# Causal attention with its query blocks in the order third, fourth, second, first

## The diff under test

The causal attention gets another order of its query blocks: third, fourth, second, first (`[2, 3, 1, 0]`) where it was fourth, third, second, first. `Plan` derives the rest from that: the operands come as k0, q2, k1, k2, k3, q3, q1, q0 (before: k0, q3, k1, k2, k3, q2, q1, q0), and the first pack has 24 maxima between the operands where it had 32.

```diff
                 small_head_stage(core, "a1", AT, w, None, cs, arrived, KS, QS, V, place, kbias, AT, True,
-                                 forward[::-1], 0, None, None,
+                                 [2, 3, 1, 0], 0, None, None,
                                  lambda sp: sp.dma_start(d1.table[:, :], a["table4"]).then_inc(d1.table_in, 16))
```

## What the kernel has to compute

```python
h = _layernorm(x, ln_w, ln_b)                 # then a causal convolution of 3 taps
q, k, v = jnp.split(hc @ attn_w, 3, axis=-1)  # 16 heads of 8
q = q * cos + _rotate_half(q) * sin
k = k * cos + _rotate_half(k) * sin
scores = jnp.einsum('bqhd,bkhd->bhqk', q, k) / jnp.sqrt(jnp.float32(D))
scores = jnp.where(causal, scores, jnp.float32(-1e+30))
p = jax.nn.softmax(scores, axis=-1)
y = jnp.einsum('bhqk,bkhd->bqhd', p, v).reshape(B, T, C)
return y @ proj_w
```

## The kernel as it stood

| | |
|---|---|
| time, median of 3 (lowest, highest) | 2198.36 us (2197.26, 2199.1) |
| profiled execution: its own time, span | 2197.67 us, 2195.8 us |
| busy over the span | PE 85%, DVE 72%, ACT 63%, POOL 14% |
| causal attention in the span | from before 1590 to about 2065 us |
| 1680 to 1695 us (block four, first pack) | PE 12.76, DVE 14.84, ACT 10.36 us busy of 15, clock 1.00 |
| 1785 to 1800 us (block four, last pack) | PE 14.49, DVE 11.43, ACT 13.96 us busy of 15, clock 1.00 |
| 1620 to 1635 us (building operands) | PE 9.99, DVE 12.20, ACT 5.29 us busy of 15, clock 0.66 |

### Profiler output for the unedited kernel

How to read it: one execution, slowest core, us unless ns; L and a number is a source line. 1 busy time by engine, 2 the same in 40 slices (tenths; PEclk the granted TensorE clock), 3 DMA queues, 4 the chain that set the end, 5 groups by cost and what they waited for, 6 DMA issues and landing times. The chain is left out here.

```text
span 2195.8 us, 40471 instructions
## 1 busy us (share of the span) xinstructions
PE 1857.3 (85%) x16064; PEld 926.7 (42%) x16064; DVE 1580.0 (72%) x2287; ACT 1379.3 (63%) x2554; POOL 304.4 (14%) x463
## 2 busy tenths in 40 slices
PE   6699999999899489468888999999477999998685
PEld 2122222222222279434566777777312332334375
DVE  5889999999993543335765677777468988886334
ACT  3389989989898333234544565666246897877321
POOL 2000000000000152413321112111210000000023
PEclk7589999999999789779998999999768999999778
DMA  5000000000000179400000000000100000000074
GB/s 159 1 4 4 7 4 5 6 4 7 4 6 4 43 225 318 138 0 1 1 1 1 1 1 1 1 1 1 50 0 1 6 6 7 7 7 10 11 270 157
DMA packets 51355, 81.35 MB, mean 37 GB/s; under 512 B 7520, under 2 KB 36192, under 8 KB 51040
## 3 DMA queue, kind: packets, MB, share of 16 engines
q1 hardware_dynamic: 46000, 70.30, 10.1%
q0 software_dynamic: 3072, 6.30, 0.9%
q10 hardware_dynamic: 2096, 2.17, 0.4%
HBM read 62.49 MB, written 11.67 MB: 34 GB/s over the span
## 5 line engine op out<-in xcount | busy, mean ns | idle before, releaser
L601 DVE TENSOR_REDUCE a_mx<-psum 128x2 f32<-128x1024 f32 (+2 forms) x832 | 908.4, 1151 | 64.6 <-PE psum L416 39.3
L544 ACT ACTIVATE a_cs<-psum 128x512 f32<-128x512 f32 (+3 forms) x1664 | 857.9, 572 | 128.4 <-PE psum L436 80.7
L459 PE MATMUL psum<-a_cs,a_V 128*16 128x256 f32 (+1 forms) x6400 | 505.6, 387 | 12.1 <-ACT a_OD L519 9.6
L416 PE MATMUL psum<-a_KS,a_QS 48*128 48x512 bf16 (+3 forms) x1664 | 328.8, 388 | 69.4 <-DVE a_mx L601 66.2
L436 PE MATMUL psum<-a_QS,a_KS 51*128 51x512 bf16 (+3 forms) x1664 | 338.4, 381 | 9.5 <-ACT a_cs L544 3.7
L1590 PE MATMUL psum<-b_VW,b_ST 128*128 128x129 f32 x2176 | 255.2, 279 | 16.2 <-DVE X L1701 16.2
L1570 PE MATMUL psum<-b_GT,AT 128*128 128x512 f32 (+3 forms) x640 | 244.6, 535 | 18.0 <-ACT b_ST L1629 18.0
L1590 PEld LDWEIGHTS psum<-b_VW,b_ST 128*128 128x128 f32 x2176 | 252.0, 196 | 17.3 <-DVE X L1701 17.3
L436 PEld LDWEIGHTS psum<-a_QS,a_KS 51*128 51x128 bf16 x1664 | 87.3, 93 | 368.1 <-ACT a_cs L544 321.5
L459 PEld LDWEIGHTS psum<-a_cs,a_V 128*16 128x16 f32 x6400 | 107.5, 94 | 262.1 <-issue 124.4
L1677 DVE TENSOR_TENSOR b_M<-b_M,b_ST 128x512 f32<-128x512 f32 (+3 forms) x288 | 176.1, 611 | 51.6 <-ACT b_ST L1629 19.3
(11 more groups left out here) (197 smaller groups left out, 1511.0 us busy)
## 6 DMA issues: line engine op xcount, KB each, us to landing
e_W<-in_l_experts SPq DMA_DIRECT2D x46, 576.0 KB, 5.1
e_W<-in_l_experts SPq DMA_DIRECT2D x22, 768.0 KB, 5.1
yg<-e_yout SPq DMA_DIRECT2D x14, 256.0 KB, 5.4
xg<-zeros SPq DMA_DIRECT2D x2, 1472.0 KB, 9.5
a_cs<-in_rope ACTq DMA_DIRECT2D x4, 512.0 KB, 9.3
a_QS<-a_mrow SPq DMA_DIRECT2D x128, 3.0 KB
a_num<-a_OD SPq DMA_DIRECT2D x128, 16.0 KB
a_den<-a_OD SPq DMA_DIRECT2D x128, 16.0 KB
```

Of the source, the lines that this page charges most:

```text
L416: mm = pe.matmul(ps[:, 2 * slot + half, 0:width], QS[rows, 2 * p + i, q_cols(qb, qt * P, P)], KS[rows, 2 * p + i, c * BLK:c * BLK + width] ...
L459: mm = pe.matmul(ps[32 * j:32 * j + 2 * HD, AV_BANK, a:b], V[:, kt, HPP * p + j, :], probs(e, a, b), start=(kt == 0 and half == 0), stop=last,
L544: act.activation(probs(e, c, BLK), ps[:, S_BANK + e % S_SLOTS, c:BLK], ACT.Exp, scale=scale).then_inc(exp_done, 1)
L601: dve.tensor_reduce(mx[:, pk % 2, qt, 2 * i:2 * i + 2, c], banks, AX.X, ALU.max).then_inc(max_done, 1)
```

## On the chip

The edit hardly moved the run time (+0.18%).

The changed kernel took 2202.72 us against 2198.07 us for the kernel before in the same rounds (medians of 34 runs each): ratio 1.0018, 95% interval 1.0013 to 1.0023, about 4 to 4.7 us slower. The profiled execution has a span of 2198.5 us against 2195.8 us. The rest of the program, which no edit here touches, took between 1704 and 1713 us in the six traces of this document, so the causal attention (the stage) is measured here by itself, from its first rotation (line 565) to the first use of its output (line 1248).

What follows compares the result with a forecast made beforehand. VectorE was taken to bound block three's last pack, with 32 maxima beside 12 steps. The joints' 8.5 us lost less the opening's 4 us saved gave 4.5 us slower, 2202.9 us, range 2196.5 to 2209.0 us.

Steps and rivals of the forecast that it cites:

- the opening: Building of the operands with the first pack's maxima between them: about 4 us saved with block three first.
- the joints: Last packs of blocks three and four beside the next block's maxima: 68.3 us together against 59.8, 8.5 us more.
- Block three's last pack: Its 12 steps carry block four's 32 maxima: 34.8 us, bounded by VectorE.
- a wait that lowers the clock: In the joint, a wait lowering TensorE's granted clock would add some us on the slow side; no chance of its own.
- Block four's last pack: Its 16 steps carry 16 maxima instead of 24: estimated 33.5 us, between 32 and 34.8, where it took 34.8 us.
- The step that they would give only part of this: Operand building: of the eight full maxima's 9.2 us only about 4 us is saved, as building goes at its own pace.
- key block three: Between the operands, its maxima become the short diagonal ones, 3.06 us a group instead of 4.62: 3.1 us saved.
- the fourth key block: Between the operands, it has no maxima in the first pack: 1 us saved, since building goes on at its own pace.
- the strongest objection in the prediction: TensorE's queue held the opening: all 9.2 us fall out; with block four's last pack at 31.5 us, 2195.7 us; no separate chance.
- The reciprocal: After the first block: it costs as before, so it adds nothing to the sum.
- both signs: The opening gets faster, by about 4 us, and the joints get slower, by 8.5 us.

## Review

### Why the prediction was right in its sum, and where its terms were off

The forecast was 4.5 us slower, 2202.9 us, from 4 us saved in the opening and 8.5 us lost at the joints, the two stretches in which one block's last pack runs beside the next block's first maxima. Measured: 2202.72 us, ratio 1.0018, with the causal attention 3.27 us longer in the trace (490.52 against 487.25 us).

**The cause.** The maxima of a pack are taken beside the steps of the pack before it. With block four after block three, 32 maxima (34.35 us of VectorE, with the pack's small operations) stand beside 12 steps, which TensorE and ScalarE do in less: the stretch, from the end of one pack's maxima to the end of the next pack's, took 36.52 us, and 29.67 us in a run in which 24 of those maxima read 128 columns a head instead of 512 and all scores were still computed. That run's stage was 6.67 us shorter than the changed kernel's, and the whole took 0.9989 (0.9981 to 0.9998) of the kernel before. So the main loss is VectorE's excess at this one joint, 6.85 us with what it did to TensorE's clock, and it is larger than the net loss. The two joints together cost 8.97 us more than before; the other 2.12 us (3.19 with what moved behind the second joint, see below) no run takes apart. The same edit in the old order, where block three's maxima stand beside block four's 16 steps, took 11.77 us of work from VectorE and nothing from the time (34.77 us in both). VectorE's idle time beside block four (17.13 us busy of 32.20 in its last pack) does not make up for its excess beside block three, since maxima have to be there before their pack.

How to read it: in the changed kernel's joint VectorE is busy 94% of the stretch (34.35 of 36.52 us), and the plain scores that TensorE computes for the maxima (line 416) wait for it. The busy share alone would not tell: in a pack of block four with its 16 steps VectorE is busy 34.44 of 36.21 us, but there TensorE is busy 35.13. What tells is the list of waits of the joint (who waited, for whom, us in total, times, longest):

```profile
PEld psum L416 <- DVE a_mx L601: 8.7, 13, 1.0
ACT a_cs L544 <- PE psum L436: 7.2, 10, 1.4
ACT a_cs L544 <- PE psum L391: 4.6, 7, 1.2
PE psum L416 <- DVE a_mx L601: 4.2, 10, 0.7
DVE a_mx L601 <- PE psum L416: 2.1, 4, 0.8
```

Weight loads and matmuls of line 416 wait for the two slots in PSUM that VectorE empties, and ScalarE's exponentials then wait for TensorE, whose other scores stand behind them in the program. Full-width maxima in a row start 1.13 us apart, and one alone takes 1.22 us: two take 2.35 us and four 4.61 us. The Trainium skill, in "VectorE: DVE Perf Modes", section "The perf-mode tier table", says that `tensor_reduce` runs only at the base rate of one element a cycle, from PSUM too; with the page's 0.96 GHz an estimate for 1024 elements is 1.07 us and a fixed part, and the trace agrees.

**The joints, forecast 8.5 us, measured 8.97.** As measured from end to end of the maxima, the two parts of the sum missed in opposite ways. Block three's last pack was put at 34.8 us, VectorE's work alone, and this term was too small: the work was 34.35 us, but the stretch took 36.52. VectorE had to wait 2.1 us for scores (the last line of the list above), in and around a stretch in which TensorE's granted clock fell from 2.4 GHz to 1.2. Windows of 4 us of the changed kernel (length, then busy us of PE, PEld, DVE, ACT and POOL, granted clock, DMA share, GB/s):

```profile
1754.00:1758.00 4.00, 3.83 (x60) 1.55 (x62) 4.00 (x5) 2.64 (x8) 0.00 (x0) 1.00 0.00 0
1758.00:1762.00 4.00, 2.80 (x42) 1.12 (x34) 4.00 (x5) 1.24 (x6) 0.00 (x0) 1.00 0.02 4
1762.00:1766.00 4.00, 3.06 (x26) 0.77 (x24) 3.62 (x4) 2.72 (x6) 0.00 (x0) 0.61 0.00 0
1766.00:1770.00 4.00, 4.00 (x32) 0.95 (x30) 3.14 (x4) 2.12 (x5) 0.00 (x0) 0.54 0.10 18
```

TensorE, held back by VectorE, was busy 2.80 of 4 us, and the clock then stood at 0.61 and 0.54 of full speed in the mean of two windows, in which VectorE fell from 4.00 to 3.62 and 3.14 us busy. The Trainium skill, in "TensorE: Matmul & The Clock Gate", section "A second HAM failure mode: psum-queue depth-cycling", tells of a kernel in which TensorE idles shortly between groups of matmuls as it cycles through PSUM, and the clock swings between its two levels. The trace agrees, with one such fall and return. The prediction named a wait that lowers the clock as a risk on the slow side and gave it no term. How much of the 2.1 us the clock made was not separated by a run; VectorE's stretches with 32 maxima beside block four's steps, at a clock of 1.00, have 1.8 us of idle time as well (34.44 of 36.21 us).

Block four's last pack, with 16 maxima, was put at 33.5 us and took 32.20, where with 24 maxima it had taken 34.77. But part of that gain only moved. The stretch behind it, with the same maxima of block two in both kernels, took 20.78 us in the changed kernel and 19.71 in the kernel before (columns as above):

```profile
1924.18:1944.96 20.78, 19.93 (x272) 7.40 (x268) 16.57 (x19) 18.03 (x40) 0.87 (x4) 1.00 0.01 2
...
1919.85:1939.56 19.71, 18.86 (x264) 7.07 (x256) 16.48 (x19) 17.05 (x38) 0.87 (x4) 1.00 0.01 2
```

More of ScalarE's and TensorE's work of the pack before falls behind the end of the maxima there (18.03 us of ScalarE against 17.05). With this 1.07 us the pack comes to 33.27 us, close to the 33.5, and the joints to 10.04 us more than before instead of 8.97. So the 8.97 is near the forecast partly because of where the stretches are cut.

**The opening, forecast 4 us, measured 3.64.** Eight full maxima, 9.2 us of VectorE, are gone from between the operands. The step that they would give only part of this held, but not its split. The prediction took 3.1 us from key block three, whose maxima are now the short diagonal ones, and 1 us from the fourth key block, which has none now. The trace has 5.0 us by the last operand's rotation, before the fourth key block's maxima would have stood: the 3.1 us, and 2.0 us more because that rotation waited 0.77 us instead of 2.80. Behind it the missing 6.1 us of the fourth key block's maxima gave nothing, and 1.3 us were lost again, so that 3.64 us were left when all operands stood. The waits of TensorE behind the last rotation, changed kernel:

```profile
PE psum L381 <- ACT a_QS L512: 8.3, 5, 2.1
```

and the kernel before:

```profile
PE psum L381 <- ACT a_QS L512: 4.7, 3, 1.7
```

With fewer maxima in between, the placing matmuls (line 381) wait longer for ScalarE to empty their banks, 8.3 us instead of 4.7. In a run with the old order in which the first pack left out its maxima over the fourth key block, so that its opening was that of the changed kernel, the operands stood 4.45 us earlier and the whole took 0.997 (0.996 to 0.9979) of the kernel before. So the strongest objection in the prediction, that all 9.2 us of the eight maxima would fall out of the opening if TensorE's queue had held it back, did not come about: behind the last rotation TensorE itself waited for ScalarE.

**The reciprocal, forecast to cost as before, cost less.** A pack that holds the first block's reciprocal was 6.00 us longer than its neighbour before (33.69 against 27.69 us) and 3.80 us longer after (40.02 against 36.22), which is a gain of 2.20 us that the prediction lacked; 0.32 us of it comes back in the pack behind it (36.54 against 36.22 us). VectorE had 3.98 us more to do in that pack before and 3.86 after, so in the changed kernel the reciprocal cost no more than VectorE's own time, and before 2 us beyond it. Windows around it in the kernel before:

```profile
1840.00:1844.00 4.00, 0.75 (x15) 0.30 (x8) 3.97 (x4) 1.66 (x4) 0.00 (x0) 0.88 0.00 1
1844.00:1848.00 4.00, 4.00 (x30) 0.94 (x32) 2.91 (x3) 1.09 (x2) 0.00 (x0) 0.50 0.00 0
1848.00:1852.00 4.00, 4.00 (x56) 1.54 (x54) 2.44 (x3) 2.36 (x6) 0.00 (x0) 0.77 0.02 4
```

and in the changed kernel:

```profile
1812.00:1816.00 4.00, 0.84 (x12) 0.19 (x4) 3.97 (x4) 1.80 (x4) 0.00 (x0) 1.00 0.00 0
1816.00:1820.00 4.00, 4.00 (x36) 0.97 (x38) 3.93 (x5) 2.05 (x4) 0.36 (x2) 0.68 0.00 0
1820.00:1824.00 4.00, 4.00 (x50) 1.08 (x42) 3.89 (x5) 2.89 (x7) 0.51 (x3) 0.89 0.00 1
```

In both, VectorE's 4 us of other work leave TensorE without a free slot (one wait of 3.2 us), and the clock drops after it, but for a shorter time in the changed kernel: from the three windows, an estimate is 6.8 us at the lower level before and 3.4 us after. That this explains the 2.20 us is read from the traces and was not tested; where the clock falls after such a stall differs between runs of the same pack (4.9 us extra instead of 6.0 in the old order with only the opening shortened).

**What the sum left out.** The end of the stage, from pack 16's maxima to the first use of the output, is the same work and took 0.98 us more, at a mean granted clock of 0.76 instead of 0.79; in the run that relieved VectorE at the joint it took 40.70 us, as before. Block two's third pack, also the same work, took 1.38 us less (18.53 against 19.91 us), at a granted clock of 0.99 instead of 0.90. No run shows why the clock fell differently in these places. Together: -3.64 (opening), +8.97 (joints), +1.07 (behind the second joint), -2.20 (reciprocal), -0.55 (rest of the packs of blocks three and four), -1.38 (block two's third pack), +0.98 (end) and +0.02 (the remainder) make the 3.27 us. The mechanism at the joints and both signs were right; that the time came within 0.2 us of the forecast is luck in part, since the joints cost more than forecast and the reciprocal and block two's third pack less.

The rule that the large pack's preparation must not stand beside a small pack's steps was also tried on an order that starts with the largest block, fourth, second, third, first: its ascending joint was 25.35 us with VectorE busy 25.00 of them, and the whole took 1.0025 (1.0011 to 1.0039) of the kernel before. So it is not enough to start with the largest block.

### What to carry to other kernels

Where one item's preparation runs beside the previous item's main work, write down both times for each adjacent pair and add the larger of the two; the reordering changes only the pairs at the joints and at the opening. Take the larger as the least that a pair costs: the two ascending pairs took 0.35 us (25.35 against 25.00) and 2.2 us (36.52 against 34.35) more than VectorE's work. Of the three orders measured the descending one was the fastest: the ascending pair cost 6.85 us here, while the spare time at the descending pair was worth nothing (11.77 us of work taken away there changed nothing). Shortening the opening alone is worth trying for itself: it gave 0.3% without any change of order, of which the opening shows 4.2 to 4.5 us and the rest is not explained, and what was left out there would have to be supplied or shown to be unneeded.

### What the runs showed of the hardware that was not expected

The granted clock falls to 1.2 GHz not only at a full stop of TensorE: in the joint it fell after a window in which TensorE was busy 2.80 of 4 us, in many short waits. And stretches of the same work repeat closely from one program to another: block four's packs with 32 maxima, away from the opening, the reciprocal and the pack behind it (36.54 and 36.58 us at a clock of 0.98), took 36.21 to 36.23 us in all ten places of the two kernels and the four other programs measured here, so that differences of half a microsecond between stretches of this kind can be read from single traces as long as the clock is at 1.00 in both.
